# Layer 3 of a four-layer attention stack: output projection, norm and stores of batches 0 to 6 placed between the heads of the last batch

### Which function is being tuned?

```python
attn = softmax(scores + mask)                     # 32 heads of 16, 8 key/value heads
out = einsum('bkgls,bksd->bkgld', attn, v)        # -> (b, l, 512)
out = out @ Wo + bo
x = out + hidden_state
mu, var = mean(x), var(x)                         # over the 512 features
return (x - mu) * rsqrt(var + 1e-6) * gamma + beta
```

### What was edited?

The output block is gone. Its work stands in the attention block:

- PE: `project_out(b, t)` is one of the four matmuls of batch b, into `work`, the one bank that is free in the last batch. The 28 of batches 0 to 6 are spread over slots 1 to 40 of the last batch, behind what the slot holds already. By the formula of `OUT_AT` they fall into slots 1, 2, 3, 5 (batch 0), 6, 8, 9, 11 (1), 12, 14, 15, 17 (2), 18, 20, 21, 22 (3), 24, 25, 27, 28 (4), 30, 31, 33, 34 (5), 36, 37, 39, 40 (6). The first of a batch waits for the add of the batch before (`out_added`), as there is one bank. Batch 7 comes behind slot 42.
- DVE: add, statistics, mean and variance, epsilon, one step per slot in the four slots behind a batch's last matmul, at the end of the slot. So the adds stand in slots 6, 12, 18, 23, 29, 35, 41.
- POOL: all eight bias adds in place in `X`, once the queries of batch 7 are spread; then, batch by batch, the power, `shift` = -mean times that, gamma (batches 0 to 6) and beta.
- ACT: `normalise`, x times scale plus `shift`, seven slots behind a batch's last matmul, in place of DVE's subtract and scale.
- SP: stores batch by batch, in the attention block.
- Batch 7 is normalised alone, with its gamma on DVE.

```diff
+    LAST = B - 1
+    SLOTS = ATTEND[1][-1] + 1
+    STEPS_OUT = LAST * KT
+    OUT_AT = {}
+    for _n in range(STEPS_OUT):
+        OUT_AT.setdefault(LAST * H3 + 1 + _n * (SLOTS - 2) // STEPS_OUT, []).append(divmod(_n, KT))
+    NORM_BEHIND = 7
+    DONE_AT = {h: b for h, steps in OUT_AT.items() for b, t in steps if t == KT - 1}
...
             later.load(sp, ins)
+            for b in range(B):
+                sp.wait_ge(out_offset, b + 1)
+                sp.dma_start(out[b], k.X[:, b, :]).then_inc(stored, 16)
+            sp.wait_ge(stored, 16 * B)
...
+            pool.wait_ge(headed, BLOCKS * PAIRS * B)
+            pool.wait_ge(later.loaded, LOADS * 16)
+            for b in range(B):
+                pool.tensor_tensor(k.X[:, b, :], k.X[:, b, :], later.rows["bo"][:], ALU.add).then_inc(residual, 1)
+            for b in range(B):
+                x, one = k.X[:, b, :], slice(b, b + 1)
+                pool.wait_ge(out_variance, b + 1)
+                pool.tensor_tensor(stats.inverse[:, one], stats.shifted[:, one], k.minus_half[0:L, 0:1], ALU.pow
+                                   ).then_inc(out_powered, 1)
+                pool.wait_ge(out_powered, b + 1)
+                pool.tensor_scalar(shift[:, one], stats.mean_var[:, b, 0:1], stats.inverse[:, one], -1.0, ALU.mult, ALU.mult
+                                   ).then_inc(out_inverted, 1)
+                if b < LAST:
+                    pool.wait_ge(out_normed, b + 1)
+                    pool.tensor_tensor(x, x, later.rows["gamma"][:], ALU.mult).then_inc(out_scaled, 1)
+                    pool.wait_ge(out_scaled, b + 1)
+                else:
+                    pool.wait_ge(out_scaled_dve, 1)
+                pool.tensor_tensor(x, x, later.rows["beta"][:], ALU.add).then_inc(out_offset, 1)
...
+            def project_out(b, t):
+                if b == 0 and t == 0:
+                    pe.wait_ge(later.loaded, LOADS * 16)
+                    pe.wait_ge(batch.values_copied, B)
+                if t == 0:
+                    pe.wait_ge(att_copied, Q3 * (b + 1))
+                    if b:
+                        pe.wait_ge(out_added, b)
+                mm = pe.matmul(work[0:L, :], attT[:, t, b * L:(b + 1) * L], later.Wo[:, t, :], start=(t == 0),
+                               stop=(t == KT - 1))
+                if t == KT - 1:
+                    mm.then_inc(out_done, 1)
...
+                for of, t in OUT_AT.get(h, ()):
+                    project_out(of, t)
+            for t in range(KT):
+                project_out(LAST, t)
...
+            def normalise(b):
+                act.wait_ge(out_inverted, b + 1)
+                x = k.X[:, b, :]
+                act.activation(x, x, ACT.Identity, bias=shift[:, b:b + 1], scale=stats.inverse[:, b:b + 1]
+                               ).then_inc(out_normed, 1)
...
+                if h - NORM_BEHIND in DONE_AT:
+                    normalise(DONE_AT[h - NORM_BEHIND])
...
+            def add_out(b):
+                dve.wait_ge(out_done, b + 1)
+                dve.wait_ge(residual, b + 1)
+                dve.tensor_tensor(k.X[:, b, :], k.X[:, b, :], work[0:L, :], ALU.add).then_inc(out_added, 1)
...
+            OUT_STEPS = (add_out, sum_out, aggregate_out, shift_out)
...
+                for behind, step in enumerate(OUT_STEPS):
+                    if h - 1 - behind in DONE_AT:
+                        step(DONE_AT[h - 1 - behind])
...
-def layer3_output(nc, k, ins, ctx, attT, out, later):
...
+            for step in OUT_STEPS:
+                step(LAST)
+            dve.wait_ge(out_normed, B)
+            x = k.X[:, LAST, :]
+            dve.tensor_tensor(x, x, later.rows["gamma"][:], ALU.mult).then_inc(out_scaled_dve, 1)
```

More of the change, by code:

```diff
@@ L3249, in _, with layer3_attention @@
                     split_queries(Q3 + m + 1)
-def layer3_attention(nc, k, ins, ctx, queries, batch, attT, later):
+def layer3_attention(nc, k, ins, ctx, queries, batch, attT, later, out):
     BLOCKS = 3
@@ L3304, in layer3_attention @@
         att_copied = sem("att_copied3")
+        stats = norm_stats(nc, own, "l3n")
+        shift = sb("l3n_shift", [L, B])
+        residual = sem("l3o_residual")
+        out_done, out_added = sem("l3o_done"), sem("l3o_added")
+        out_summed, out_aggregated = sem("l3o_summed"), sem("l3o_aggregated")
+        out_variance, out_powered = sem("l3o_variance"), sem("l3o_powered")
+        out_inverted, out_normed = sem("l3o_inverted"), sem("l3o_normed")
+        out_scaled, out_scaled_dve = sem("l3o_scaled"), sem("l3o_scaled_dve")
+        out_offset = sem("l3o_offset")
+        stored = sem("l3o_stored")
+        LOADS = 2 * Q3 + len(later.rows)
         def wait_probsT(eng, h):
@@ L3404, in _ @@
                         batch.project_values(pe, work, b + 1, VALUES.index(x))
+                for of, t in OUT_AT.get(h, ()):
+                    project_out(of, t)
+            for t in range(KT):
+                project_out(LAST, t)
         @block.scalar
         def _(act):
-            for h in range(HEADS + TURN):
+            def normalise(b):
[3 more added lines that the diff above has]
+                               ).then_inc(out_normed, 1)
+            for h in range(LAST * H3 + SLOTS):
                 if h < HEADS:
@@ L3413, in _ @@
                 x = h - TURN
-                if x >= 0 and x % 2 == 0:
+                if 0 <= x < HEADS and x % 2 == 0:
                     act.wait_ge(turned, x + 1)
@@ L3427, in _ @@
                         batch.stack_hi(act, b + 1, *divmod(STACK.index(x), 2))
+                if h - NORM_BEHIND in DONE_AT:
+                    normalise(DONE_AT[h - NORM_BEHIND])
+            for h in range(LAST * H3 + SLOTS - NORM_BEHIND, LAST * H3 + SLOTS):
+                if h in DONE_AT:
+                    normalise(DONE_AT[h])
+            normalise(LAST)
         @block.vector
@@ L3438, in copy_attended, with sum_out, aggregate_out, shift_out @@
                                   ).then_inc(att_copied, 1)
+            def add_out(b):
+                dve.wait_ge(out_done, b + 1)
+                dve.wait_ge(residual, b + 1)
+                dve.tensor_tensor(k.X[:, b, :], k.X[:, b, :], work[0:L, :], ALU.add).then_inc(out_added, 1)
+            def sum_out(b):
+                dve.wait_ge(out_added, b + 1)
+                dve.bn_stats(stats.six[:, b, :], k.X[:, b, :]).then_inc(out_summed, 1)
+            def aggregate_out(b):
+                dve.wait_ge(out_summed, b + 1)
+                dve.bn_aggr(stats.mean_var[:, b, :], stats.six[:, b, :]).then_inc(out_aggregated, 1)
+            def shift_out(b):
+                dve.wait_ge(out_aggregated, b + 1)
+                dve.tensor_scalar(stats.shifted[:, b:b + 1], stats.mean_var[:, b, 1:2], 1e-6, None, ALU.add
+                                  ).then_inc(out_variance, 1)
+            OUT_STEPS = (add_out, sum_out, aggregate_out, shift_out)
             for h in range(HEADS + DIVIDE + 2 * Q3):
@@ L3559, in layer3 @@
             layer3_queries(nc, k, ins, ctx, queries, batch)
-            layer3_attention(nc, k, ins, ctx, queries, batch, attT, later)
-        layer3_output(nc, k, ins, ctx, attT, out, later)
+            layer3_attention(nc, k, ins, ctx, queries, batch, attT, later, out)
 def program(nc, ins, out):
```

### What does the profiler show before the change?

The page is one execution under the profiler, slowest core; times in us unless marked ns, Lnnn a source line. Parts: engine busy times, 40 slices in busy tenths (PEclk is TensorE's granted clock), DMA queues, the critical chain, the costliest instruction groups (busy, mean ns, idle before and its releaser), DMA issues. The chain is left out here.

```text
span 3377.8 us, 48217 instructions
## 1 busy us (share of the span) xinstructions
PE 3059.4 (91%) x17461; PEld 2582.4 (76%) x17461; DVE 1934.5 (57%) x3934; ACT 1493.1 (44%) x3436; POOL 879.2 (26%) x903
## 2 busy tenths in 40 slices
PE   5999898888879789999999988999999997989997
PEld 4777498575534689989899888998989987955663
DVE  2444533539952666665665775657556555147774
ACT  2444442330121344465544644446544454247771
POOL 0222400326621311141010531105001141055632
PEclk9999999989989899999999999999999998988997
DMA  4131020110010410124110340103301023021110
GB/s 126 66 99 40 26 75 1 49 29 0 0 38 0 135 46 27 46 70 131 36 54 20 93 142 28 54 20 92 118 27 54 20 82 103 1 76 40 59 23 20
DMA packets 131966, 182.78 MB, mean 54 GB/s; under 512 B 17743, under 2 KB 99548, under 8 KB 131740
## 3 DMA queue, kind: packets, MB, share of 16 engines
q1 hardware_dynamic: 119012, 143.96, 13.9%
q0 software_dynamic: 12544, 35.77, 3.4%
q10 hardware_dynamic: 184, 0.05, 0.0%
HBM read 165.88 MB, written 13.86 MB: 53 GB/s over the span
## 5 line engine op out<-in xcount | busy, mean ns | idle before, releaser
L71 PE MATMUL l2a<-l_arena,l_arena 128*128 128x400 f32 (+2 forms) x1856 | 651.9, 351 | 39.5 <-DVE l_arena L2798 16.3
L72 PE MATMUL l2a<-l_arena,l_arena 128*128 128x400 f32 (+2 forms) x1856 | 632.7, 341 | 0.0
L73 PE MATMUL l2a<-l_arena,l_arena 128*128 128x400 f32 (+2 forms) x1856 | 632.5, 341 | 0.0
L71 PEld LDWEIGHTS l2a<-l_arena,l_arena 128*128 128x128 f32 (+1 forms) x1856 | 352.4, 190 | 62.3 <-issue 53.2
L72 PEld LDWEIGHTS l2a<-l_arena,l_arena 128*128 128x128 f32 (+1 forms) x1856 | 353.8, 191 | 2.7
L73 PEld LDWEIGHTS l2a<-l_arena,l_arena 128*128 128x128 f32 (+1 forms) x1856 | 352.6, 190 | 2.0
L2663 ACT ACTIVATE l_arena<-l2a 121x384 fp32r<-121x384 f32 (+1 forms) x208 | 99.7, 480 | 441.9 <-PE l2a L2438 441.9
L2458 PE MATMUL l2a<-l_arena,l_arena 121*128 121x384 f32 (+1 forms) x768 | 279.3, 364 | 3.2 <-DVE l_arena L2864 3.2
L2460 PE MATMUL l2a<-l_arena,l_arena 121*128 121x384 f32 (+1 forms) x768 | 263.9, 344 | 0.0
L2459 PE MATMUL l2a<-l_arena,l_arena 121*128 121x384 f32 (+1 forms) x768 | 263.2, 343 | 0.0
L2313 POOL DMA_DIRECT2D p_dram_layer<-l_arena x128 | 62.7, 495 | 727.1 <-DVE l_arena L2864 725.4
(11 more groups left out here) (441 smaller groups left out, 7012.0 us busy)
## 6 DMA issues: line engine op xcount, KB each, us to landing
l_arena<-in_L_xattn_wq_dram SPq DMA_DIRECT2D x32, 512.0 KB
l_arena<-in_L_xattn_wk_dram SPq DMA_DIRECT2D x32, 512.0 KB
l_arena<-in_L_xattn_wv_dram SPq DMA_DIRECT2D x32, 512.0 KB, 3.6
l_arena<-in_L_xattn_wo_dram SPq DMA_DIRECT2D x64, 256.0 KB, 2.7
l_arena<-ctxT_hi POOLq DMA_DIRECT2D x16, 724.0 KB, 4.5
l_arena<-ctxT_lo POOLq DMA_DIRECT2D x16, 724.0 KB, 6.0
l0mlp_staged<-in_L_xattn_mlp_w_dram SPq DMA_DIRECT2D x16, 512.0 KB, 4.1
l2mlp_staged<-in_L_xattn_w_fc_dram SPq DMA_DIRECT2D x16, 512.0 KB, 4.2
```

The lines of the kernel that those rows point to most:

```text
L71: pe.matmul(out, cut_a(a.hi), cut_b(b.hi), start=start, stop=False)
L72: pe.matmul(out, cut_a(a.hi), cut_b(b.lo), start=False, stop=False)
L73: return pe.matmul(out, cut_a(a.lo), cut_b(b.hi), start=False, stop=stop)
```

### How long did it take before?

| what | value |
|---|---|
| median of 3 runs | 3368.26 us (3365.68 to 3368.28) |
| profiled execution, span from first to last instruction | 3377.8 us |
| mean granted clock of TensorE, share of full | 0.952 |
| busy: PE, DVE, ACT, POOL | 91%, 57%, 44%, 26% of the span |

### What did the forecast say?

The attention's tail was taken as bound by a PE at half speed, not waits, with output work following. Removing 32.1 us there and adding 13.0 to the last batch nets 19.1 less: 3349 us, range 3338 to 3361.

### Did it help?

The kernel needs nearly the same time, 0.47% less.

The changed kernel takes 3354.4 us in the median of 16 runs; the kernel before, run beside it, 3369.07 us, also of 16. The ratio is 0.9953, 95% interval 0.9942 to 0.9964: 12 to 20 us less, 15.8 us in the middle. Forecast were 19 us less and a range that holds the time. One of the 16 runs of the changed kernel was slow, 4023.72 us at a mean granted clock of 0.712; the median counts it, the ratio does not. The profiled span is 3357.6 us.

What follows compares the result with a forecast made beforehand.

Steps and rivals of the forecast that it cites:

- The tail: From the last divisions to the end: 51.0 us shrink to 18.9, so 32.1 us are removed.
- Slots 0 to 10: Start of the last batch: seven steps partly fill idle time, plus a wait in slot 6; +5.0 us.
- Slots 11 to 18: Last batch, stretch with divisions: DVE sets the pace and PE waits through the one bank; +7.0 us.
- Slots 19 to 36: Last batch: 24.7 us at full clock instead of 26.6, -2.0, plus 2.0 for one clock dip.
- Slots 37 to 42: End of the last batch's attention: six pieces and three steps take 7.4 us instead of 6.4; +1.0.
- Rival 1, the clock: PE stays at half clock in slots 11 to 42 despite the added work: 3377.7 us; chance 7%.
- Rival 2, costlier hand-overs: All six waits for the add cost like slot 12's, plus a second clock dip: +8, 3357 us; chance 20%.
- Rival 3, POOL: 14 gamma and beta adds between the heads each stop DVE: +17.6, 3366.8 us; chance 3%.
- the narrow reading: DVE locks the port shared with GpSimd only in a two-port mode or with two SBUF inputs.
- the eight bias adds: POOL's 10 us after spreading for batch 7, ending near 3266, before slot 0: cost nothing.
- Rival 4: PE absorbs all the moved work, no stall and no dip: 9 us better, 3340 us; chance 15%.

Runs made afterwards that it cites:

- the filled gap: Changed kernel plus five unread projection steps on PE during the last divisions: 3.6 us from first real step to add, tail 16.45 us, slot 0 to end 84.9 us.
- the second profile: The changed kernel, unedited, profiled again: 86.6 us from slot 0 to the end, against 85.1 in its first profile.
- PE's steps alone: Kernel before plus the 28 projection steps of batches 0 to 6 on PE, results unread, no waits for adds: slot 0 to last division 58.2 us.
- a division a step: Changed kernel, each of batch 7's four projection steps waiting only for its own division: 81.8 us from slot 0 to the end.
- other places: Changed kernel with the 28 steps in other slots, only four steps and no add among the divisions: 81.5 us from slot 0 to the end.
- both improvements: Changed kernel with other slots for the steps and each last step behind its own division: median 3342.77 us, ratio 0.9917 against the kernel before.

### Why was the prediction right?

- *The tail.* Right: 32.1 forecast, 32.3 to 32.8 measured. The slow start of the last projection was in the sum, 5.4 us, and the filled gap shows that it comes from PE's standing still before; in the second profile it is 6.0. Three small terms were off; with their gaps they are 0.5 us too high together, most of the 0.7 between the tail of 18.9 in the sum and the 18.2 of the first profile: the power takes 0.55 on one column, not the 1.02 of four; `shift` 0.26, below my 0.55 but inside its bounds; ACT's normalise 0.81, above the 0.62 of the row that I took. By group (busy us, mean ns | idle before):

```profile
L3376 POOL TENSOR_TENSOR l3n_inverse<-l3n_shifted,minus_half 100x1 f32<-100x1 f32 x8 | 4.4, 554 | 40.2 <-DVE l3n_shifted L3526 40.2
L3379 POOL TENSOR_SCALAR l3n_shift<-l3n_mean_var,l3n_inverse 100x1 f32<-100x1 f32 x8 | 2.1, 264 | 0.8
L3470 ACT ACTIVATE X<-X,l3n_shift,l3n_inverse 100x512 f32<-100x512 f32 x8 | 6.4, 806 | 20.9 <-POOL l3n_shift L3379 20.9
```

- *Slots 0 to 10, +5.0.* Right to 0.1, and confirmed by PE's steps alone (17.19: the same without the wait in slot 6).
- *Slots 11 to 18, +7.0.* Right, and for the reason given: the waits in slots 12 and 18 are 2.0 and 2.4 us, and without a batch boundary among the divisions (and with two steps fewer) the stretch falls to 8.95.
- *Slots 19 to 36, 2.0 for a dip.* The total is right partly by luck: 26.6 forecast, 26.9 to 27.2 measured, from two terms that were off and offset each other. Heads, pieces and steps take 24.50 in PE's steps alone, where the sum has 23.5. With the 1.25 of slot 36 that leaves 1.1 to 1.4 for the dip in this stretch, where the sum has 2.0; a part of the dip falls ahead of it, since the step of slot 18 takes 2.00 instead of 1.07. What brings the dip is open. The forecast put it down to the divisions, from batch 6. In all four profiles whose PE stops for the adds in slots 12 and 18 (two of the changed kernel, a division a step, the gap filled) the clock dips there, once or twice. In the three that have the steps without these waits (PE's steps alone, other places, both improvements) it stays at 1.00 over the same divisions. That speaks for the waits, but it does not show them to be the cause: in batch 6 the same divisions stand without such a wait, and behind them the clock dips in six of the ten profiles. It does in both of the kernel before and in neither of the changed kernel, whose windows at the places of the earlier trace rows are:

```profile
3251.40:3255.00 3.60, 2.69 (x17) 1.90 (x15) 3.56 (x13) 2.55 (x6) 3.44 (x4) 1.00 0.02 5
3255.00:3258.40 3.40, 3.21 (x24) 2.76 (x25) 3.33 (x12) 2.97 (x7) 3.40 (x4) 1.00 0.00 0
```

- *Slots 37 to 42, +1.0.* Too small by 0.4: a step between two pieces takes 1.03 us, not 0.86 (from the step at 3330.55 to the next piece 1.01).
- *Rival 1, the clock.* Refuted, by the changed kernel and by PE's steps alone. *Rival 2, costlier hand-overs:* slots 12 and 18 cost what the sum says, slot 36 its 1.25, and in slots 24 and 30 there is no wait. *Rival 3, POOL:* L3538, the former L3448, has a mean of 0.532 in the last batch, where POOL now does gamma and beta; unchanged from the earlier trace rows:

```profile
L3538 DVE CUSTOM_DVE_ANT_0 probs<-scores,mask 100x363 f32<-100x363 f32 x32 | 16.9, 532 | 19.6 <-PE scores L3414 18.9 <-issue 0.6
```

On the shared port of "SBUF — State Buffer" in the Trainium skill, section "SBUF: two separate sides", the narrow reading holds: POOL's two-input adds and products take 1.27 beside DVE's heads, and beta no longer has DVE's gamma of other batches beside it. But the eight bias adds, which the forecast put at nothing, have a small price ahead of slot 0: they run beside DVE's operation on `keys` in batch 6, which has two inputs in SBUF. Two of its four take 1.65 and 1.33 us in the changed kernel, where each takes 0.53 in the kernel before (the last line):

```profile
3259.32 1.65 DVE L3117 TENSOR_TENSOR keys<-keysT,keys_hi 32x363 fp32r<-32x363 f32 x1
...
3262.41 1.33 DVE L3117 TENSOR_TENSOR keys<-keysT,keys_hi 32x363 fp32r<-32x363 f32 x1
...
3260.96 0.53 DVE L3117 TENSOR_TENSOR keys<-keysT,keys_hi 32x363 fp32r<-32x363 f32 x1
```

Batch 6 takes 37.5 us in all six profiles with the change and 36.9 to 37.3 in the four without; the table does not hold these 0.2 to 0.6 us.

- *Rival 4:* its condition takes other places for the steps; the placed kernel has neither stalls for adds nor dips. Its price was too high: the attention is 4.3 to 5.3 us shorter there, not 9.

That the ratio's middle is 15.8 and the stretch gives 18 to 20 I put down to the scatter ahead of slot 0 and, for a small part, to the bias adds; the interval holds both, and no run here tells more.

### What carries over to other kernels?

What moved work costs depends on the stretch that takes it: a TensorE that had stood at half clock took 24 us of full-width matmuls for 5. Most of the further price came with the one buffer between two engines, at the places where the consumer was the slower one; put the hand-overs where it has time, and look at how much of the last step must really wait for all of its inputs. Sum such a change slot by slot and let two half-changes, each engine's work alone, show what is left to the coupling.

### What was not expected of the hardware?

- TensorE stood at 0.50 while its row was busy 18.10 of 18.10 us, doing transposes, scores and 32-column pieces; with 12 full-width steps among the same operations, in slots 19 to 36 of the kernel with PE's steps alone, it stood at 1.00 (24.24 of 24.50 us busy). A full busy row does not tell which level is granted.
- The power on POOL takes 0.55 us for one column of 100 rows and 1.02 for four, so its cost goes with the columns: about 0.16 us each on 0.4 fixed, an estimate from these two.
